# Another order of the work in the opening, the loop and the drain of a graph layer with an MLP

## What was changed

The first products of the graph weights start on thirds of the load. In the opening, group 0's four products by W3 are all made ahead of the preparation of the attention weights, and the rest of its graph layer is woven between that. In a pass of the loop, the first key product and the score spread move ahead of the transposition of the attention blocks, the second key product behind it, the pooled rows ahead of the gather's transposition, and both ahead of the graph layer's last product; ScalarE's order follows. In the drain, VectorE's work is put in another order: the low parts of the last group's rows ahead of the other group's logits, most of the splits of W2 later, and the first hidden split ahead of the last merge; six tiles of W2 are split there in place of eight. TensorE waits for the last merge ahead of the first down product. The last group's output goes out in four stores.

```diff
+            def store_last(g):
+                for t in range(T):
+                    sp.wait_ge(mlp["out_taken"], g * T + t + 1)
+                    sp.dma_start(out_g[g][:, t, :], o_sb[:, t, :]).then_inc(mlp["stored"], 16)
...
-            store(G - 1)
+            store_last(G - 1)
...
-                    split_hidden(g, m, first)
+                    if not first or m > 0:
+                        split_hidden(dve, g, m, first)
...
             def down(g, k, first):
...
+                if first and k == 0:
+                    pe.wait_ge(h_ready, G * T)
...
                 @block.sync
...
                     def opening():
...
+                        for c in range(C):
+                            for n, src in (("w1", gW1), ("w2", gW2)):
+                                sp.dma_start(gnn_raw[n][:, c, :], chunks(src)[:, c, :]).then_inc(q[f"w12_loaded{c}"], 16)
...
                 @block.scalar
...
                     def both(a, b, nxt, far):
...
                             z_exp(b)
+                            k_take(b, (0,))
                         if a is not None:
                             fn_take(a)
                         if b is not None:
-                            k_take(b, (0,))
+                            k_take(b, (1,))
                         if a is not None:
                             nf_take(a)
-                        if b is not None:
-                            k_take(b, (1,))
...
                 @block.vector
...
                     def drain(a, b):
...
-                        queries(b)
                         both_scales(a)
                         nh_rows(a, final)
+                        queries(b)
+                        lows(NHT_BANK, NHT, "nht_hi", "nht_lo", a, range(C), final)
                         logits(b)
                         w1_low(dve, 0)
                         probabilities(b)
-                        lows(NHT_BANK, NHT, "nht_hi", "nht_lo", a, range(C), final)
...
                         row_take(b)
-                        for m in range(2):
-                            w2_low(dve, m)
+                        unrouted(a, final)
+                        w2_low(dve, 0)
                         queries(a, final)
-                        unrouted(a, final)
                         merge(b)
                         logits(a, final)
-                        for m in range(2, 4):
-                            w2_low(dve, m)
                         probabilities(a, final)
-                        for m in range(4, 7):
-                            w2_low(dve, m)
                         normalise(dve, 0)
-                        for m in range(7, W2_AHEAD):
+                        for m in range(1, 3):
                             w2_low(dve, m)
                         scale_rows(dve, 0)
+                        for m in range(3, W2_AHEAD):
+                            w2_low(dve, m)
                         for c in range(C):
                             turned_low(dve, 0, 0, c)
                         row_take(a, final)
+                        split_hidden(dve, 0, 0, True)
                         merge(a, final)
...
                     def opening():
...
-                        key_and_value_bias()
                         km_low(0)
+                        att_logits(0)
+                        x_rows(1)
+                        att_product(0)
+                        att_blocks(0)
                         km_low(1)
                         router_column()
+                        key_and_value_bias()
+                        query_weights()
+                        xt_lo(1)
+                        x1_take(0, range(T))
...
                 @block.tensor
...
                     def both(a, b, nxt, far):
...
+                        if b is not None:
+                            keys(b, (0,))
+                            spread(b)
                         if a is not None:
                             fn_t(a)
                         if b is not None:
-                            keys(b, (0,), late=lambda: nf_inputs(a))
-                            spread(b)
+                            keys(b, (1,), late=lambda: nf_inputs(a))
                         elif a is not None:
                             nf_inputs(a)
                         if a is not None:
                             nf(a)
-                        if b is not None:
-                            keys(b, (1,))
                         if nxt is not None:
                             xt(nxt)
                         if b is not None:
                             keys(b, (2,))
                             gather(b)
+                            pooled_rows(b)
+                            gather_t(b)
                         if a is not None:
                             x1_rows(a, nxt is not None)
                         if b is not None:
-                            gather_t(b)
-                            pooled_rows(b)
                             picked_queries(b)
...
                     def opening():
...
                         xt(0, first=True)
+                        pe.wait_ge(q["u_step"], 3)
+                        queries_t(0, range(C))
+                        twice_mapped(0, range(T))
+                        att(0)
+                        once_mapped(0, range(T))
...
-                        twice_mapped(0, range(T))
-
+                        fn_t(0)
...
+                        nf_inputs(0)
+                        nf(0)
                         pe.wait_ge(q["qo_loaded"], 32)
                         by_feature(16, WQ, col["b1"], bank[6]).then_inc(q["bq_mm"], 1)
-                        att(0)
+                        xt(1)
+                        x1_rows(0, True)
...
-                        once_mapped(0, (0, 1))
-                        both(0, None, 1, 2)
+                        queries_t(1, range(C))
+                        twice_mapped(1, range(T))
+                        att(1)
+                        once_mapped(1, (0, 1))
```

More of the change, by code:

```diff
@@ L275, in mlp_groups @@
             group(G - 1, 1, False, True)
-        W2_AHEAD, UP_AHEAD = 8, 2
+        W2_AHEAD, UP_AHEAD = 6, 2
         def turned_high(act, g, odd, c):
@@ L314, in up, with split_hidden @@
             mm.then_inc(mlp["h_mm"], 1)
+        def split_hidden(dve, g, m, first):
+            dve.wait_ge(mlp["gelu_done"], g * FC + m + 1)
+            if m >= R3:
+                dve.wait_ge(mlp["out_mm"], g * (FC - 1) + m - R3 + 1)
+            elif not first and m < R3 - 1:
+                dve.wait_ge(mlp["out_mm"], g * (FC - 1) + m - R3 + 2)
+            elif not first:
+                dve.wait_ge(mlp["out_tile"], g * T)
+            nc.vector.tensor_copy(HID[0][:, m % R3, :], hid_f[:, m % R3, :]).then_inc(mlp["h_hi"], 1)
+            dve.wait_ge(mlp["h_hi"], g * FC + m + 1)
+            nc.vector.tensor_tensor(HID[1][:, m % R3, :], hid_f[:, m % R3, :], HID[0][:, m % R3, :], ALU.subtract)\
+                .then_inc(mlp["h_lo"], 1)
         def w1_high(act, c):
@@ L350, in store @@
                 sp.dma_start(out_g[g], o_sb[:, :, :]).then_inc(mlp["stored"], 16)
+            def store_last(g):
+                for t in range(T):
+                    sp.wait_ge(mlp["out_taken"], g * T + t + 1)
+                    sp.dma_start(out_g[g][:, t, :], o_sb[:, t, :]).then_inc(mlp["stored"], 16)
             sp.wait_ge(h_stored, 16 * G)
             mlp_groups(sp, group)
-            store(G - 1)
-            sp.wait_ge(mlp["stored"], 16 * G)
+            store_last(G - 1)
+            sp.wait_ge(mlp["stored"], 16 * (G - 1 + T))
         def mlp_gpsimd(pool):
@@ L378, in mlp_vector @@
         def mlp_vector(dve):
[L379 to L391, removed]
             def out_take(g, stored):
@@ L462, in group @@
                 down(g, FC - 1, first)
-            pe.wait_ge(h_ready, G * T)
             mlp_groups(pe, group)
@@ L479, in program @@
                 "prob_ready pt_mm pt_taken u_rows_mm u_rows_taken ctx_mm ctx_taken r_mm r_taken st_mm st_taken out_mm "
-                "gnn_small_loaded small_loaded w12_loaded w34_loaded kvm_loaded qo_loaded ones_set spread_made b1_spread wa_mm w3_mm "
+                "gnn_small_loaded small_loaded w12_loaded0 w12_loaded1 w12_loaded2 w34_loaded kvm_loaded qo_loaded ones_set spread_made b1_spread wa_mm w3_mm "
                 "w4_mm wa_hi w3_hi w43_hi w4t_taken wa_lo w3_lo w43_mm w43_lo u_step kvm_hi kvm_lo wv_ready c_mm kv_mm br_mm bq_mm wr_step b_step u_mm "
@@ L554, in chunked @@
                             sp.dma_start(dst[:, :, :], chunks(src)).then_inc(q[into], 16)
-                        chunked(gnn_raw["w1"], gW1, "w12_loaded")
-                        chunked(gnn_raw["w2"], gW2, "w12_loaded")
+                        for c in range(C):
+                            for n, src in (("w1", gW1), ("w2", gW2)):
+                                sp.dma_start(gnn_raw[n][:, c, :], chunks(src)[:, c, :]).then_inc(q[f"w12_loaded{c}"], 16)
```

(53 more changed lines are left out.)

## What the kernel has to compute

```python
def reference(x, adj, ...):                 # x: (128, 64, 384), adj: (128, 64, 64)
    x = x + gnn(_layernorm(x), adj, adj, W1..W4, b1..b4)
    return x + ffn(_layernorm(x), g1, b1, ..., W1, bf1, W2, bf2)

def gnn(x, sec, sen, ...):                  # per graph of 64 nodes
    q, k = x @ W1.T + b1, x @ W2.T + b2
    att = q @ k.T / 28.0
    dia = softmax(where(sec == 0, NEG, att)); prior = softmax(where(sec == 0, NEG, 2.0*sec + 4.0*sen))
    fusion = softmax(where(sec == 0, NEG, dia * prior))
    g_x1 = (fusion @ x) @ W3.T + b3
    no_self = softmax(where(sec == 1, NEG, att))
    return g_x1 + (no_self @ g_x1) @ W4.T + b4

def ffn(hidden, ...):                       # l = 64, d = 384, 12 heads, F = 1536
    normed = _ln(hidden, g1, b1)
    scores = sigmoid(normed @ Wr + br)
    idx = top_k(-scores, 10)                # these rows take attention, the rest a mix
    attn_out = softmax(q @ k.T / sqrt(32)) @ v @ Wo + bo
    pooled = (scores / (sum(scores) + 1e-6)) @ normed
    mix_out = (normed + scores * pooled) @ Wm + bm
    h = hidden + where(in_idx, attn_out, mix_out)
    return h + gelu(_ln(h, g2, b2) @ W1 + bf1) @ W2 + bf2
```

## Where the time went without the edit

| what | value |
|---|---|
| median of three runs | 1850.43 us |
| profiled execution: its time, its span | 1849.65 us, 1847.9 us |
| TensorE (PE) busy | 1781.8 us, 96% |
| VectorE (DVE) busy | 1131.0 us, 61% |
| ScalarE (ACT) busy | 652.7 us, 35% |
| chain that ended last, share of TensorE | 94% |
| PE busy in 0 to 100 us | 75.65 us |
| PE busy in 500 to 900 us | 394.06 us |
| PE busy in 980 to 1020 us | 27.46 us |

### Its profile

One profiled execution on the slowest core, in us unless ns is written; L12 is line 12 of the kernel. 1 busy time (PEld: TensorE's weight loads), 2 busy tenths in 40 slices (PEclk: granted clock), 3 DMA queues, 4 the chain that ended last, 5 costly groups with the idle time before them and its releaser, 6 DMA issues.

```text
span 1847.9 us, 34345 instructions
## 1 busy us (share of the span) xinstructions
PE 1781.8 (96%) x13400; PEld 1516.0 (82%) x13400; DVE 1131.0 (61%) x2741; ACT 652.7 (35%) x1270; POOL 72.3 (4%) x69
## 2 busy tenths in 40 slices
PE   7799999999999999999977999999999999999999
PEld 5688777887877877778865899999998999999998
DVE  3478777787777787777765544445444544444543
ACT  2344444544545444445434222222222222222221
POOL 2000000000000000000000000000000000000000
PEclk8799999999999999999987999999999999999999
DMA  5011110111101111101221111111011111111010
GB/s 147 21 38 56 39 54 34 37 54 37 54 34 44 47 54 37 53 35 37 79 77 52 52 51 52 52 51 39 29 40 45 51 51 51 51 51 51 20 50 17
DMA packets 66679, 88.90 MB, mean 48 GB/s; under 512 B 11890, under 2 KB 66164, under 8 KB 66628
## 3 DMA queue, kind: packets, MB, share of 16 engines
q1 hardware_dynamic: 64768, 87.63, 14.0%
q0 software_dynamic: 512, 0.35, 0.2%
q10 hardware_dynamic: 1348, 0.21, 0.1%
HBM read 50.43 MB, written 37.75 MB: 48 GB/s over the span
## 4 chain that ended last, share of the span: by engine, by line
PE 94%; DVE 3%; ACT 1%; issue 1%; DMA 1%; ACTq 0%; DVEq 0%
PE bank L1386 27%; PE bank L312 22%; PE bank L446 22%; PE bank L1577 3%; PE bank L1481 2%; PE bank L1543 2%; PE bank L1606 2%; PE bank L1554 2%; PE bank L1438 1%; PE bank L1494 1%; PE bank L1588 1%; PE bank L1413 1%; PE bank L300 1%; PE bank L1614 1%; DVE FN L1036 1%; PE bank L1521 1%
## 5 line engine op out<-in xcount | busy, mean ns | idle before, releaser
L446 PE MATMUL bank<-w2s,hid 128*128 128x384 f32 x2304 | 438.9, 338 | 3.2 <-issue 3.2
L446 PEld LDWEIGHTS bank<-w2s,hid 128*128 128x128 f32 x2304 | 406.2, 189 | 17.1 <-issue 3.8
L371 ACT ACTIVATE kT<-bank,hb 128x512 f32<-128x512 f32 x192 | 132.1, 688 | 635.2 <-PE bank L312 635.2
L388 DVE CAST hid<-kT 128x512 fp32r<-128x512 f32 x192 | 82.0, 427 | 419.8 <-ACT kT L371 419.8
L312 PE MATMUL bank<-nht,w1s 128*128 128x512 f32 x864 | 217.0, 396 | 0.0
L312 PEld LDWEIGHTS bank<-nht,w1s 128*128 128x128 f32 x864 | 161.4, 189 | 30.6 <-issue 0.6
L312 PE MATMUL bank<-wk,w1s 128*128 128x512 f32 x576 | 149.5, 394 | 0.0
L390 DVE TENSOR_TENSOR hid<-kT,hid 128x512 fp32r<-128x512 f32 x192 | 133.0, 693 | 6.6
L312 PEld LDWEIGHTS bank<-wk,w1s 128*128 128x128 f32 x576 | 106.6, 187 | 17.5
L1386 PE MATMUL bank<-w3t,xt 128*128 128x384 f32 x576 | 116.8, 347 | 0.0
L1386 PE MATMUL bank<-w43t,xt 128*128 128x386 f32 x576 | 115.0, 350 | 0.0
(11 more groups left out here) (278 smaller groups left out, 2380.4 us busy)
## 6 DMA issues: line engine op xcount, KB each, us to landing
x_in<-in_x SPq DMA_DIRECT2D x16, 768.0 KB, 4.6
x_scratch<-x SPq DMA_DIRECT2D x16, 768.0 KB, 3.6
hid<-h_scratch SPq DMA_DIRECT2D x16, 768.0 KB, 4.5
x<-x_scratch SPq DMA_DIRECT2D x16, 768.0 KB, 6.1
out<-y_sb SPq DMA_DIRECT2D x16, 768.0 KB, 3.6
h_scratch<-y_sb SPq DMA_DIRECT2D x15, 768.0 KB, 3.6
raw_w<-in_L_gnn_W SPq DMA_DIRECT2D x4, 576.0 KB, 9.8
w_raw<-in_L_ffn_W SPq DMA_DIRECT2D x3, 768.0 KB, 8.9
```

Of the source, the lines that this page charges most:

```text
L371: nc.scalar.activation(hid_f[:, m % R3, :], bank[4 + m % 2][:, :], ACT.Gelu, bias=hb[:, m:m + 1]).then_inc(mlp["gelu_done"], 1)
L388: nc.vector.tensor_copy(HID[0][:, m % R3, :], hid_f[:, m % R3, :]).then_inc(mlp["h_hi"], 1)
L446: mm = nc.tensor.matmul(bank[t][:, 0:D], HID[a][:, k % R3, ts], W2S[b][:, k, :], start=(k == 0 and i == 0), stop=(k == FC - 1 and i == 2))
```

## Measured

The kernel now needs 2.4% less time.

The changed kernel takes 1803.95 us (median of four runs, 1802.81 to 1807.78) against 1849.49 us: a ratio of 0.9758, interval 0.974 to 0.9775. It is 2.4% faster; the median moved by 45.5 us, and the profiled spans by 1847.9 - 1801.0 = 46.9 us. The forecast was 1818 us.

What follows compares the result with a forecast made beforehand. TensorE, busy for 96% of the span, was taken as the bound, so only its gaps and ends could be won: 13 + 10 + 6.8 + 1.3 = 31 us off 1850.4, 1819 us, 1818 with the clock; range 1806 to 1830 us.

Steps and rivals of the forecast that it cites:

- a higher clock: Opening: the denser order may lift the granted clock, taking the forecast from 1819 to 1818 us.
- Opening: Opening: group 0 and bias products fill TensorE's wait at the attention blocks' transposition; 13 us gained.
- Loop: Loop, 14 passes: a key product and the score spread fill the 0.85 us wait for the blocks; 10 us net.
- a gather whose hiding product moved away: Loop: the gather's transposition loses the product that hid its copy; a cost of 0.15 us a pass.
- Drain: Drain: shorter waits for low parts and last probabilities, and an earlier first down product; 6.8 us.
- the wait for the last group's low parts: Drain: this 5.3 us wait goes, as VectorE makes them before the other group's logits; 4 us with the new wait.
- a new wait of 1.2 us: Drain: the turned probabilities then wait about 1.2 us, a cost set against the vanished low parts wait.
- 1.7 us of a later wait: Drain: 1.7 us of the 5.3 us wait for the last probabilities, as weight splits and rows' update leave the chain.
- 1.1 us ahead of the first down product: Drain: the first hidden split precedes the last merge, so the first down product need not wait; 1.1 us.
- End: End: a store of one tile shortens the 4.05 us between the last sum and the span's end by 1.3 us.
- The way to a slower kernel: Loop: gather's transposition waits 1 us, next query product 2 us, in 14 passes; 42 us, 1861 us; slower 0.03.

## Afterwards

### Why the prediction was right in direction and too small

**The main cause.** The kernel became 45.5 us faster because TensorE, which bounds it, stopped standing still in three places, and because the products behind two of the drain's waits then no longer ran at half the granted clock. Made alone, the earlier key product in each loop pass took the kernel from 1849.9 to 1832.1 us, the new opening to 1831.2 us and the new drain to 1834.7 us; the traces of the whole change give these parts 15.0, 15.6 and 13.7 us. Alone the three moved the median by 17.8, 18.7 and 15.2 us, 51.7 in all; each is uncertain by about 3 us, and the first 12 down products ran faster in two of them than in the kernel before (2.32 in place of 4.18 us), so the times between marks, points that both kernels pass with the same products behind them, are the better sizes.

The forecast added up 13 us for the opening, 10 for the loop, 6.8 for the drain, 1.3 for the end and 1 for a higher clock. The mechanism, waits that disappear, was right in each. What failed is the size: a wait was priced at its idle time alone, and waits that the new order also removes were left out, most of all in the drain.

**Opening: right, a little small.** I reasoned that the 13.8 us wait for the first group's attention blocks disappears behind group 0's own products, and sized it at 13 us, with 1 us more for the granted clock. The wait is gone, and the mark behind it, the transposition of group 0's mapped rows, comes 15.6 us earlier. Not counted were two waits right behind the blocks, 0.68 and 1.43 us, which went too, while the waits ahead of group 0's first product grew by 1.3 us. The products up to the mark took 0.9 us less, at a mean granted clock of 0.87 in place of 0.85, so the 1 us was about right. What the load in thirds gives, which the forecast put at nothing, no run shows apart.

**Loop: the right wait, mis-sized.** I took 0.85 us of shown idle time in each of 14 passes, 11.9 us (the 14 pieces that the view of TensorE's waits counts from 150 to 930 us are not quite the passes: they include the drain's, which stays, and miss the first pass's at 131.54 us, so the sum is right by luck), and deducted 0.15 us a pass for a gather whose hiding product moved away. With only the key product and the score spread moved, a pass went from 56.68 to 55.59 us: 1.09 us, more than the idle time. With the gather's new order as well it was 55.61 us, so the deduction was about 0.02 us. The wait cost more than its idle time because the products at its edge also closed up: the next product starts 6.36 us after the mixing products began, before they end at 6.53, where it began 6.53 + 0.85 us after them before. That is 1.03 us of the 1.09; what the products behind it gain and lose in the new order nearly cancels.

**Drain: the step that failed most, 6.8 us forecast and 13.7 measured.** I priced the wait for the last group's low parts less a new wait of 1.2 us, 1.7 us of a later wait and 1.1 us ahead of the first down product: 6.8 us. Each of these sizes was about right: the new wait measured 1.36 us, the later one fell by 1.40 us, the idle time ahead of the down product from 3.20 to 2.14 us. Two things were left out. The change also makes the last group's rows ahead of the queries of the group before, and that took away a 2.46 us wait that I had not counted (two new waits, 0.46 and 0.38 us, gave some of it back). And the products behind the waits were slow: the last group's 12 transpositions, 96 logit products and 18 mixing products took 3.35, 3.35 and 5.43 us before, and 1.59, 1.99 and 3.46 us after, at a granted clock of 1.00. That the clock and not a neighbour engine did this is shown by the kernel in which TensorE filled the unchanged waits with products that nobody reads: the granted clock stayed at 1.00 in place of 0.50, the logit products took 1.99 us, and the kernel took 1843.6 in place of 1849.9 us. In the whole change, shorter waits are 8.1 us of the drain's 13.7 us, and stretches of products that took less time the other 5.7 us; the mean granted clock of the drain went from 0.83 to 0.93. Not all of the 5.7 us is the clock: with the waits filled, at 1.00, the 12 transpositions still took 2.37 us against 1.59, as they waited for their rows tile by tile, so about 0.8 us of it is such waiting. The forecast named the clock only for the opening, for 1 us. The waits that are left still have this price: behind the 3.86 us wait three groups of 16 products take 2.07, 2.06 and 2.07 us at a granted clock of 0.50, and took 1.16 us each at 1.00 with the waits filled.

The two levels are 1.2 and 2.4 GHz (0.50 and 1.00 in the rows). The Trainium skill, page "TensorE: Matmul & The Clock Gate", Part 1, says of this that "the default state is throttled, and activity releases the throttle"; the filled waits agree: with activity in them, 1.00 was granted where 0.50 was before.

**End: right.** Four stores of one tile were to save 1.3 us, a size that no row gave; the span now ends 2.46 us after VectorE's last sum in place of 4.05, 1.6 us. The four kernels that made other changes and kept the one store end 3.96 to 4.02 us after it.

**The way to a slower kernel** that I named, a 3 us wait in every pass for ScalarE and VectorE, did not come: the loop of the kernel after shows no wait of TensorE at all.

**The range** ended at 1806 us, and the kernel took 1804. All terms but the 1 us for the clock counted idle time or the store. The parts as measured add up to 15.6 + 15.0 + 13.7 + 0.9 + 1.6 = 46.8 us; the 0.9 us lie in the first down products, whose time differs between kernels for a cause that stays open.

### What to carry to other kernels

On a kernel bound by TensorE, price a wait by the next common mark, not by its idle time: read the granted clock of the stretch behind it and the duration of the same products where nothing waits, and add the difference. When a block of calls is reordered, list every wait of the stretch and ask of each whether the new order also removes it. In this kernel that made 1.09 us of a wait of 0.85, and 13.7 us of a drain whose waits fell by 8.1. A cheap test of a clock loss is to fill the wait with products that nobody reads and to see whether the next ones become faster.

### What the runs showed of the hardware that was not expected

- A 0.85 us wait was worth 1.09 us of a pass, at a granted clock of 1.00.
- TensorE doing 118 more products made the kernel 0.3% faster (0.9961 to 0.998).
- Whether a wait is followed by slow products differs between kernels: after the same idle time of 3.20 us ahead of the first down product, 12 products took 4.18 us in the kernel before and with the new opening alone, 3.65 us with the waits filled, and 2.32 us with only the key product moved, at granted clocks of 0.50, 0.60 and 1.00. Part of a gain of this kind, here 2 us, is therefore not a property of the order. What sets it stays open.
- One kernel's runs differ by the clock as well: with the new opening alone they went from 1829.2 us at a mean granted clock of 0.987 to 1836.59 us at 0.981, so that a single profile sizes a part no better than by some us.
